# Experts of a mixture layer: the gates' second exponential as a power on GpSimd, three low parts between the gates' halves, and the first biases two units later

**Profiler page.** How to read it: one execution, slowest core, us unless ns; L and a number is a source line. 1 busy time by engine, 2 the same in 40 slices (tenths; PEclk the granted TensorE clock), 3 DMA queues, 4 the chain that set the end, 5 groups by cost and what they waited for, 6 DMA issues and landing times.

```text
span 1761.7 us, 35497 instructions
## 1 busy us (share of the span) xinstructions
PE 1665.8 (95%) x11136; PEld 1513.4 (86%) x11136; DVE 1179.1 (67%) x3193; ACT 1304.5 (74%) x4205; POOL 1133.9 (64%) x1293
## 2 busy tenths in 40 slices
PE   6899998799999999999997996999999999999898
PEld 3788887688999999999996885899999999988897
DVE  5567668577775666566776787777777777776322
ACT  5677777598888888887874554898898988988321
POOL 5455536899998989898962214565655656676454
PEclk8899999899999999999998999999999999999998
DMA  4111211100000000000002010000000000000000
GB/s 148 51 40 36 67 32 55 43 19 13 19 19 13 15 24 13 20 13 20 13 7 93 23 30 8 13 9 12 10 12 13 9 13 16 17 15 15 10 19 25
DMA packets 32841, 45.87 MB, mean 26 GB/s; under 512 B 5264, under 2 KB 21904, under 8 KB 32656
## 3 DMA queue, kind: packets, MB, share of 16 engines
q1 hardware_dynamic: 32656, 43.59, 8.2%
HBM read 39.39 MB, written 4.19 MB: 25 GB/s over the span
## 4 chain that ended last, share of the span: by engine, by line
PE 75%; POOL 9%; DVE 7%; ACT 4%; issue 3%; DMA 1%; SPq 0%; POOLq 0%; DVEq 0%; ACTq 0%
PE pA L293 5%; PE pA L295 5%; PE pA L294 5%; PE pS L1112 4%; PE pF L293 4%; PE pF L295 4%; PE pF L294 4%; PE pS L1801 3%; PE pA L626 3%; PE pA L627 3%; PE pA L628 3%; PE pO L1131 3%; PE pF L827 3%; PE pT L1809 3%; PE pO L293 2%
## 5 line engine op out<-in xcount | busy, mean ns | idle before, releaser
L293 PE MATMUL pA<-Wh,XTh 128*128 128x512 f32 (+1 forms) x512 | 220.4, 430 | 7.4 <-SPq L119 3.8
L1533 POOL TENSOR_TENSOR f_sw<-f_sw,f_sin 128x512 f32<-128x512 f32 x128 | 181.8, 1420 | 34.6 <-ACT f_sw L1242 34.6
L295 PE MATMUL pA<-Wh,XTl 128*128 128x512 f32 (+1 forms) x512 | 188.7, 369 | 0.0
L294 PE MATMUL pA<-Wl,XTh 128*128 128x512 f32 (+1 forms) x512 | 188.4, 368 | 0.0
L1242 ACT ACTIVATE f_sw<-pA 64x512 f32<-64x512 f32 x256 | 151.5, 592 | 34.9 <-PE pA L628 31.1
L1536 POOL TENSOR_TENSOR f_sw<-f_sw,f_RB 128x512 f32<-128x512 f32 x128 | 169.5, 1324 | 10.0
L626 PE MATMUL pA<-XTh,Wh 128*128 128x256 f32 x512 | 163.8, 320 | 5.3 <-DVE f_qT L1385 5.3
L1914 ACT ACTIVATE x_P<-x_P,x_nm 128x192 f32<-128x192 f32 (+1 forms) x256 | 127.8, 504 | 49.9 <-DVE x_nm L1995 49.9
L1743 POOL TENSOR_TENSOR x_QR<-x_QR,x_t 128x512 f32<-128x512 f32 x64 | 82.2, 1284 | 103.5 <-DVE x_QR L1708 103.5
L628 PE MATMUL pA<-XTh,Wl 128*128 128x256 f32 x512 | 145.9, 285 | 0.0
L627 PE MATMUL pA<-XTl,Wh 128*128 128x256 f32 x512 | 145.8, 285 | 0.0
(11 more groups left out here) (317 smaller groups left out, 6278.8 us busy)
## 6 DMA issues: line engine op xcount, KB each, us to landing
RAW<-in_w_f SPq DMA_DIRECT2D x32, 256.0 KB, 2.6
RAW<-in_w_x SPq DMA_DIRECT2D x32, 192.0 KB, 2.4
RAW<-in_w_x SPq DMA_DIRECT2D x32, 160.0 KB, 2.3
x_base<-in_w_x0b SPq DMA_DIRECT2D x20, 192.0 KB, 2.5
RAW<-in_w_ff SPq DMA_DIRECT2D x8, 288.0 KB, 2.7
R<-in_x SPq DMA_DIRECT2D x4, 512.0 KB, 7.4
x_spill<-R SPq DMA_DIRECT2D x8, 256.0 KB, 2.0
RAW<-in_w_moe SPq DMA_DIRECT2D x8, 256.0 KB, 2.6
```

The costliest lines, as they stand in the source:

```text
L293: e.matmul(o, ah, bh, start=first, stop=False)
L294: e.matmul(o, ah, bl, start=False, stop=False)
L295: return e.matmul(o, al, bh, start=False, stop=last)
L1533: e.tensor_tensor(y, y, bc(sind[:, :], 1, 2), ALU.mult).then_inc(q["swm"], 1)
```

**Starting point.**

| | us |
|---|---|
| median of 3 runs (1757.66 to 1762.4) | 1759.58 |
| the profiled execution | 1763.62 |
| its span, first to last instruction | 1761.7 |
| TensorE busy (share of the span) | 1665.8 (95%) |
| VectorE busy | 1179.1 (67%) |
| ScalarE busy | 1304.5 (74%) |
| GpSimd busy | 1133.9 (64%) |
| mean granted TensorE clock | 0.978 |

**Reference program.**

```python
def _moe(h, w_gate, we1, be1, we2, be2):
    raw = jax.nn.softmax(x @ w_gate, axis=-1)          # 4 experts
    top_vals, top_idx = jax.lax.top_k(raw, 2)
    w = jax.nn.softmax(top_vals, axis=-1)              # of two values
    comb = jnp.zeros((t, E)).at[jnp.arange(t)[:, None], top_idx].add(w)
    hmid = jax.nn.gelu(jnp.einsum('td,edi->tei', x, we1) + be1[None], approximate=False)
    eout = jnp.einsum('tei,eid->ted', hmid, we2) + be2[None]
    return jnp.einsum('te,ted->td', comb, eout)
```

**Patch.** Three things change, all in `experts`. The second exponential goes from ScalarE to GpSimd, as a power of a constant tile `euler` filled with 2.718281828459045; in its place ScalarE runs a Gelu of one column into an unused tile. VectorE does the low parts of units 0 to 2 (`LOWS = 3`) between the first and the second half of the gates, behind line 2371. And the biases of units 0 to 4 are moved: none at units 0 and 1, that of unit 0 at unit 2, those of 1 and 2 at unit 3, those of 3 and 4 at unit 4; from unit 5 on as before.

```diff
@@ experts
+            LOWS = 3
+            euler = sb("moe_e", [P, NB], F32, scope)
@@ act
                 e.wait_ge(q["v"], 2)
                 e.activation(lg[:, :, :], lg[:, :, :], ACT.Exp).then_inc(q["ex1"], 1)
-                e.wait_ge(q["v"], 13)
-                e.activation(v2[:, :], v2[:, :], ACT.Exp).then_inc(q["ex2"], 1)
+                e.activation(unused[:, :], mhalf[:, 0:1], ACT.Gelu)
                 for c in range(NU):
@@ dve, gates
                     step(e.tensor_tensor(v2[:, :], v2[:, :], w1[:, :], ALU.subtract))
+                    for c in range(LOWS):
+                        low(c)
                     e.wait_ge(q["ex2"], 1)
                     step(e.tensor_scalar(w1[:, :], v2[:, :], 1.0, None, ALU.add))
@@ dve
                 gates()
+                late = {0: (), 1: (), 2: (0,), 3: (1, 2), 4: (3, 4)}
                 for c in range(NU):
                     i = c // E - 1
-                    low(c)
+                    if c >= LOWS:
+                        low(c)
                     if c:
                         combine(c - 1)
-                    bias(c)
+                    for x in late.get(c, (c,)):
+                        bias(x)
@@ pool
+                e.memset(euler[:, :], 2.718281828459045).then_inc(q["euler"], 1)
+                e.wait_ge(q["euler"], 1)
+                e.wait_ge(q["v"], 13)
+                e.tensor_tensor(v2[:, :], euler[:, :], v2[:, :], ALU.pow).then_inc(q["ex2"], 1)
                 e.wait_ge(q["const"], 64)
```

More of the change, by code:

```diff
@@ L2177, in experts @@
             q = {x: sem("moe_" + x) for x in
-                 ("raw0", "raw1", "hi", "split", "v", "ex1", "ex2", "ntr", "nhi", "nlo",
+                 ("raw0", "raw1", "hi", "split", "v", "ex1", "euler", "ex2", "ntr", "nhi", "nlo",
                   "bias", "comb", "xb", "ctx", "ck", "ckb", "csq", "cp", "crk", "ckn", "ct", "cte", "cv", "cve", "const", "table",
```

**Effect.** The kernel needs nearly the same time, 0.25% less.

The changed kernel takes 1756.42 us (median of 13 runs, 1753.15 to 1759.28), the kernel before in the same comparison 1761.39 us (13 runs, 1756.28 to 1764.11). The ratio is 0.9975, with a 95% interval of 0.9966 to 0.9983: clear of no change, by 3.0 to 6.0 us of 1761, and, at 0.25%, short of the 0.3% that I had set as the bound for calling it faster. Two more comparisons of the same kernel gave 0.9975 (0.9964 to 0.9985) and 0.9974 (0.9962 to 0.9985).

A forecast was written before the change was run, and what follows sets the result against it. Bound: waits handed between TensorE, VectorE and ScalarE at the expert phase's start, then TensorE's lower clock. 3.0 us earlier start, 2.3 clock, 0.3 second wait, less a copy wait: 5.5 us off, 1754.1 us; range 1751.5 to 1758.0.

The forecast's parts named there:

- first down product: TensorE at the expert phase's start: first down product at 945.65 instead of 948.67, 3.0 us earlier.
- power of 2.9 us: GpSimd's second exponential as a 128x16 power: 2.9 us from a line through two rows, bounds 1.7 and 5.7 us.
- first context product: TensorE after the first five units' products: start at 952.9 instead of 958.64, 5.7 us earlier.
- wait for the context copy: TensorE's second context product may wait 0.4 us for VectorE's copied bank, making the gain there 5.3 us.
- ScalarE's wait for the context loads: ScalarE after the third high part: stands from 946.3 to 948.9 for the last context load, at no cost.
- The table load: ScalarE's Gelu table load: pulled forward by the dummy Gelu to 940.7, so the first Gelu can start about 942.2.
- smaller sum of 1.28 us: ScalarE's table load: 1.28 us without the skill page's 1.38 us drain, which would cut the gain by some 0.2 us.
- Rival (a): TensorE comes back at the lower clock at the phase start: gain 3.3 us, time 1756.3 us; chance 0.23.
- The room of 1 us: GpSimd's power has some 1.0 us to spare, up to about 3.95 us; beyond that it costs one for one.
- the upper bound of the power: GpSimd's power at 5.7 us, taking the 2-column row as all slope, 16 x 0.36.
- rival (b): GpSimd's power takes 5.7 us, 1.8 us beyond its cover: gain 3.5 us, time 1756.1 us; chance 0.10.
- Rival (d): VectorE or the next loads give the gain back later in the phase: kernel stays at about 1759; chance 0.05.

The follow-up runs named there:

- e_after: The changed kernel itself, run once more; ratio to the kernel before 0.9975 (0.9964 to 0.9985).
- e_after_2: The changed kernel again, timed beside the kernel with the load first and biases in old places; ratio to the kernel before 0.9974 (0.9962 to 0.9985).
- e_two_powers: The changed kernel with one more power of 2.9 us on GpSimd ahead of the one that counts; one profiled run, not timed, table at 123.39 us.
- e_bias_home: The changed kernel with its biases back in their old places, each behind its own unit's combine; ratio to the kernel before 1.0002 (0.9990 to 1.0014).

**Why the prediction was right, and where not.**

**The forecast.** 1754.1 us, 0.31% less, with a range of 1751.5 to 1758.0; measured 1756.42, 0.25% less by the ratio. The time lies in the range, and the interval of the ratio (0.9966 to 0.9983) holds the forecast's 0.9969. I gave 0.45 to faster and 0.49 to no difference by the 0.3% bound; it fell on the latter side, at a line on which I had put the forecast itself. Of the 2.3 us by which the time is above the forecast, 1.8 are the starting point: I took 1759.58, the median of three runs, and that of 13 is 1761.39.

**The steps of the sum.** From the gates' first instruction, predicted and found: first low part 5.10 and 5.07 us; first down product 5.80 and 5.82; power of 2.9 us and 2.91; last instruction of the gates over at 9.8 and 9.74; first context product 5.7 and 5.67 us earlier than before; second one 5.3 and 5.35, with a wait for the context copy (0.4 predicted, 0.16 shown at the product, which comes 4.91 us behind the first one instead of 4.59). ScalarE's wait for the context loads came up as described (2.48 us before 945.95) and costs nothing. The table load stands where I put it (0.84 us), though the dummy that was to pull it forward was not needed. The dummy starts 0.02 us behind it, without the drain that the Trainium skill (ScalarE: Activation LUTs, What ACT_TABLE_LOAD costs) adds; the rows decide for the smaller sum of 1.28 us. Of 5.5 us in the sum 5.2 are there at the end of the phase.

**Rival (a), the clock.** In ten of ten profiles with the first down product at 5.8 us it took 0.38 to 0.40 us, as at full speed. When the clock rose, at 3.0 us in e_after or at 5.9 in e_after_2, made next to no difference to the first context product (13.12 and 13.16). But the cover is thinner than I made it. I had taken TensorE's clock of 944.24 for granted; in the profile of the changed kernel the up products of units 2 and 3 ran at 1.2 GHz to their end (0.42 us at 942.23), the wait was 0.31 us and not 1.1, and the clock rose at 5.6 us, just ahead of 942.96. In six of the ten the granted clock rose only between 5.3 and 5.9 us, in three of them just after the down product had started. That it was back in time is in part luck: my sum had its moment from one trace. The rival did not occur; that it never does was not shown.

**Where the step failed: the price of a longer power.** I wrote that beyond 3.95 us it "costs one for one", that nothing of the gain is left at 9.3 us and that 5.7 us would still leave 3.5. The room of 1 us was about right, the slope was not: 5.8 us of power leave 0.3 us of gain at the table (123.39 for 123.66), and 14.5 us give a kernel 0.55% slower where I had 0.3%. Two things that I had not in the slope: a power that ends near 11 us or later pushes the second half of the gates beside GpSimd's table products (1.5 us become 3.3), and TensorE's longer wait is followed by work at 1.2 GHz. So the upper bound of the power, had it come true, would have meant next to no gain: by the one profile of e_two_powers my rival (b) was priced 3 us too well, and its time would have been some 1759.3 us, outside my range. The forecast did not need that price, as the power took the 2.91 us of the line.

**Rival (d), lost later in the phase.** The two stretches of 100 us ahead of the table load, equal in work and length, rule it out up to there.

**Open.** The changed kernel gives 4.4 us by time (3.0 to 6.0) and 5.1 to 5.4 in its three profiles, which fits. The kernel with the load first gives 7 to 9 us by time and 5.5 to 5.7 in its two profiles. If the load landed later in the executions that left no trace, the kernels that wait for it would lose more there than their profiles show; no run here shows that, and it stays a guess.

**What to carry to other kernels.**

An in-order engine that stands at a wait holds up everything queued behind it: look for short work whose inputs are ready and whose consumer is idle, and move it ahead of the wait; then look at once for the next wait on the same list, since undoing any one of the three parts here left no gain that could be timed. Ask of a load that holds up the list whether it can be issued earlier, too: with it first, the biases could stay where they were. Price a lost cover with what the delayed work then runs into (here another engine's products beside it, and TensorE's lower clock around waits of 2.85 and 3.49 us), not with its own length. For an effect of a few tenths of a per cent, measure positions from an instruction just ahead of the change: the spans of two executions differed by 10.4 us, of which 5.2 belonged to it.

**What was not expected of the hardware.**

- A wait of TensorE of 2.85 us was followed by some six microseconds of work at 1.2 GHz (e_bias_home: a granted clock of 1.00 until 954.1, 0.9 us ahead of the wait's end, then 0.51 in the mean from 954 to 961); the matmul behind a wait of 2.06 us in the trace of before ran at full speed. The loss from the lower clock, about 1.3 us at the first context product and 2.9 at the second, came on top of the wait's own 2.85.
- VectorE's operations on 128x64 elements took 0.74 to 0.77 us instead of 0.22 beside GpSimd's products of 128x256: more than three times as long, where the larger biases had only gone from 0.87 to at most 1.47 us a pair.
- GpSimd's powers of 2, 8 and 16 columns, 0.72, 1.67 and 2.91 us, lie on one line, though the first two have a fixed exponent of -0.5 and the third a fixed base with exponents that vary.
